# Front of a routed recurrent block: routing first on every engine, the slot table read and converted by GpSimd, two places for u and for B's rows

**Profiler page.** One profiled execution on the slowest core, in us unless ns is written; L12 is line 12 of the kernel. 1 busy time (PEld: TensorE's weight loads), 2 busy tenths in 40 slices (PEclk: granted clock), 3 DMA queues, 4 the chain that ended last, 5 costly groups with the idle time before them and its releaser, 6 DMA issues. The chain is left out here.

```text
span 2035.3 us, 29262 instructions
## 1 busy us (share of the span) xinstructions
PE 1859.4 (91%) x8968; PEld 1453.9 (71%) x8968; DVE 1854.6 (91%) x2009; ACT 1225.0 (60%) x1790; POOL 1292.3 (63%) x615
## 2 busy tenths in 40 slices
PE   6788659999999999999999999999999999999940
PEld 3322248888788878887888888888888888888830
DVE  6598579889998999899989998999899999999899
ACT  3547677556655665566556665657555755665543
POOL 1088536667766776678667866786678667866630
PEclk9998779999999999999999999999999999999975
DMA  9147554335412451235213511451136212621296
GB/s 311 67 52 96 148 197 142 116 122 155 108 63 73 146 118 62 72 135 107 79 62 124 124 62 62 150 124 62 62 124 147 66 62 103 173 76 64 100 355 245
DMA packets 84901, 240.06 MB, mean 118 GB/s; under 512 B 12736, under 2 KB 13632, under 8 KB 72512
## 3 DMA queue, kind: packets, MB, share of 16 engines
q1 hardware_dynamic: 68160, 205.14, 30.4%
q0 software_dynamic: 16384, 33.63, 9.0%
q10 hardware_dynamic: 256, 0.26, 0.1%
HBM read 170.45 MB, written 68.55 MB: 117 GB/s over the span
## 5 line engine op out<-in xcount | busy, mean ns | idle before, releaser
L1183 DVE TENSOR_TENSOR_SCAN a_sb<-a_sb,state,ub_sb 128x512 f32<-128x512 f32 x512 | 895.0, 1788 | 10.0 <-issue 6.3
L1092 POOL TENSOR_TENSOR ub_sb<-u_sb,brow_sb 128x1024 f32<-128x1024 f32 x256 | 629.8, 2461 | 401.6 <-DVE a_sb L1183 398.8
L824 PE MATMUL pm<-xTh,w1l 128*128 128x512 f32 x1024 | 423.1, 413 | 6.9 <-POOL w1l L1077 5.5
L824 PE MATMUL pm<-w2h,hl 128*128 128x512 f32 x1024 | 422.8, 413 | 0.1
L826 PE MATMUL pm<-w2h,hh 128*128 128x512 f32 x1024 | 401.8, 392 | 0.0
L826 PE MATMUL pm<-xTh,w1h 128*128 128x512 f32 x1024 | 401.7, 392 | 0.0
L825 PE MATMUL pm<-w2l,hh 128*128 128x512 f32 x1024 | 398.5, 389 | 0.0
L825 PE MATMUL pm<-xTl,w1h 128*128 128x512 f32 x1024 | 398.1, 389 | 0.0
L1154 DVE SCALAR_TENSOR_TENSOR s_acc_keep<-pt,ct_keep,s_acc_keep 128x512 f32<-128x512 f32 x480 | 353.4, 737 | 19.6 <-PE pt L856 18.9
L971 ACT ACTIVATE a_sb<-delta_sb,neg_a_keep 128x512 f32<-128x512 f32 x512 | 330.9, 715 | 6.7
L856 PE MATMUL pt<-ident_keep,a_sb 128*128 128x128 f32 x2048 | 306.3, 272 | 5.6 <-DVE a_sb L1183 5.5
(11 more groups left out here) (163 smaller groups left out, 1962.2 us busy)
## 6 DMA issues: line engine op xcount, KB each, us to landing
raw_keep<-in_w SPq DMA_DIRECT2D x64, 1024.0 KB, 7.2
brow_sb<-b_chunks SPq DMA_DIRECT2D x128, 256.0 KB
moe_rows<-zeros SPq DMA_DIRECT2D x8, 1280.0 KB, 6.4
xn_rows<-xn_sb SPq DMA_DIRECT2D x8, 1024.0 KB, 9.3
delta_chunks<-ln_sb SPq DMA_DIRECT2D x8, 1024.0 KB
u_chunks<-u_now_sb SPq DMA_DIRECT2D x16, 512.0 KB
delta_sb<-delta_chunks SPq DMA_DIRECT2D x8, 1024.0 KB, 7.3
u_sb<-u_chunks SPq DMA_DIRECT2D x16, 512.0 KB, 3.9
```

The costliest lines, as they stand in the source:

```text
L824: pe.matmul(out, sl, mh, start=start, stop=False)
L1092: pool.tensor_tensor(ub[:, h], u[:, 2 * h:2 * h + 2, :], brow[:, m % 2:m % 2 + 1, :].to_broadcast([P, 2, CH]), ALU.mult).then_inc(s_["bmul ...
L1183: op = dve.tensor_tensor_scan(abuf[:, m, 2 * h + k, :], abuf[:, m, 2 * h + k, :], ub[:, h, k, :], state[:, ds(col, 1)], ALU.mult, ALU.add)
```

**Timings so far.**

| what | value |
|---|---|
| median of 3 runs | 2051.39 us (2039.24 to 2051.54) |
| the profiled execution's own time | 2037.07 us |
| its span | 2035.3 us |
| TensorE busy, mean granted clock | 1859.4 us (91%), 0.963 |
| VectorE busy | 1854.6 us (91%) |
| ScalarE busy | 1225.0 us (60%) |
| GpSimd busy | 1292.3 us (63%) |
| first instruction of the main loop | 275.8 us |

**Computes.**

```python
xn = _layernorm(x)
# recurrence
x_conv = silu(conv1d(xn, conv_w, 4 taps) + conv_b)
proj = x_conv @ xproj_w.T                      # 128 + 16 (B) + 16 (C)
delta = softplus(proj[..., :128] @ dtproj_w.T + dtproj_b)
h_t = exp(delta * A) * h_{t-1} + delta * B * x_conv
s = einsum('btdn,btn->btd', h_all, C) + xn * D_param
# experts
scores = softmax(xn @ wg); gate_vals, idx = top_k(scores, 2)
pos = cumsum of one_hot(idx) per expert; valid = pos < 1024
disp[idx, pos] += xn
eo = gelu(disp @ fc1_w + fc1_b) @ fc2_w + fc2_b
y = sum over the 2 picks of gate * eo[idx, pos]
return x + s * silu(y)
```

**Modification.**

- The exponential of the scores and the negated decay's exponential come first in ScalarE's second part, ahead of the silus. TensorE counts the masks around the first projection, in banks of `pT` instead of `pC`.
- The halo columns of a chunk are copied by one instruction after the four blocks, not by one after each; the logits' matmul no longer waits for them, and the next turn waits for all of the chunk before.
- VectorE normalises chunk 0 before it measures chunk 1.
- The slot table is read through GpSimd's DMA queue instead of SyncE's, and GpSimd makes the row indices, the indices for the adds and the gates; VectorE did that after its fifth chunk.
- `u_now` has two places (in the space of `xn`, free by then), `bcrows` two, each with its own semaphores.

```diff
-        bcrows = sb("bcrows_sb", [2 * N, CH])
+        bcrows = sb("bcrows_sb", [2 * N, 2, CH])
-        u_now = sb("u_now_sb", [P, KT, CH])
+        u_now = xn
...
+        def copied(ch):
+
+            return KT * ch + sum((c + 1) % CPB != 0 for c in range(ch))
...
                 for n, h in enumerate(HALVES):
                     sp.wait_ge(s_["u_done"], 2 * ch + n + 1)
                     apart(sp, s_["sp_at"])
-                    sp.dma_start(dr.u[ch, :, h], u_now[:, h]).then_inc(s_["u_out"], 16)
-
-            for ch in range(NCH - 4):
-                store_du(ch)
-            sp.wait_ge(s_["scattered"], 16 * 2 * NT)
-            sp.dma_start(filled[:], dr.slots[0:TRASH].rearrange("(e p j) k -> p e j k", p=P, j=TILES)).then_inc(s_["table"], 16)
-            for ch in range(NCH - 4, NCH):
+                    sp.dma_start(dr.u[ch, :, h], u_now[:, ch % 2, h]).then_inc(s_[f"u_out{ch % 2}"], 16)
+
+            for ch in range(NCH):
                 store_du(ch)
...
             def turn(ch):
                 pe.wait_ge(s_["normed"], ch + 1)
+                if ch > 0:
+                    pe.wait_ge(s_["xT_copied"], copied(ch))
                 for kt in range(KT):
-                    if ch > 0:
-                        pe.wait_ge(s_["xT_copied"], KT * (ch - 1) + kt + 1)
...
             def logits_T(ch):
-                pe.wait_ge(s_["xT_copied"], KT * ch + KT)
+                pe.wait_ge(s_["xT_copied"], copied(ch) + KT)
...
-                if ch == 3:
-                    pe.wait_ge(s_["placed"], 2)
...
+            def count(s):
+                pe.wait_ge(s_["masks"], s + 1)
+                for k, w in enumerate((tri, ones)):
+                    mm = pe.matmul(pT[:, s, k * NT * E:(k + 1) * NT * E], w[:], mask[s][:].rearrange("p t e -> p (t e)"), start=True, stop=True)
+                mm.then_inc(s_["counted"], 1)
...
             convolve(0)
             convolve(1)
+            pe.wait_ge(s_["xT_copied"], copied(NCH))
+            count(0)
             project(0)
+            count(1)
             turn_c(0)
+            pe.wait_ge(s_["tallied"], 2)
             widen_dt(0)
-
-            pe.wait_ge(s_["silu"], 2 * KT)
-            for s in range(2):
-                pe.wait_ge(s_["masks"], s + 1)
-                if s == 1:
-                    pe.wait_ge(s_["tallied"], 1)
...
                 for kt in range(KT):
                     act.wait_ge(s_["xT"], KT * ch + kt + 1)
-                    op = act.activation(xnT[:, ch, kt, HALO:], pT[:, kt, :], ACT.Copy)
-                    if (ch + 1) % CPB != 0:
-                        op = act.activation(xnT[:, ch + 1, kt, 0:HALO], pT[:, kt, CH - HALO:], ACT.Copy)
-                    op.then_inc(s_["xT_copied"], 1)
+                    act.activation(xnT[:, ch, kt, HALO:], pT[:, kt, :], ACT.Copy).then_inc(s_["xT_copied"], 1)
+                if (ch + 1) % CPB != 0:
+                    act.activation(xnT[:, ch + 1, :, 0:HALO], pT[:, :, CH - HALO:], ACT.Copy).then_inc(s_["xT_copied"], 1)
...
-                if ch > 0:
-                    act.wait_ge(s_["b_out"], 16 * ch)
-                act.activation(bcrows[:], pX[0:2 * N, 1, :], ACT.Copy).then_inc(s_["bc_rows"], 1)
+                if ch >= 2:
+                    act.wait_ge(s_[f"b_out{ch % 2}"], 16 * (ch // 2))
+                act.activation(bcrows[:, ch % 2, :], pX[0:2 * N, 1, :], ACT.Copy).then_inc(s_["bc_rows"], 1)
...
+            act.activation(keep["neg_a"][:].rearrange("p n k -> p k n"), chan[:, :, C_ALOG:], ACT.Exp).then_inc(s_["neg_a"], 1)
+            act.wait_ge(s_["shifted"], 1)
+            act.activation(rt[1][:], rt[0][:], ACT.Exp).then_inc(s_["exped"], 1)
             silu(0)
+            silu(1)
             copy_projection(0)
             store_b(0)
-            silu(1)
             copy_ct(0)
-            act.wait_ge(s_["shifted"], 1)
-            act.activation(rt[1][:], rt[0][:], ACT.Exp).then_inc(s_["exped"], 1)
-            act.activation(keep["neg_a"][:].rearrange("p n k -> p k n"), chan[:, :, C_ALOG:], ACT.Exp).then_inc(s_["neg_a"], 1)
             copy_z(0)
...
+            pool.wait_ge(s_["scattered"], 16 * 2 * NT)
+            pool.dma_start(filled[:], dr.slots[0:TRASH].rearrange("(e p j) k -> p e j k", p=P, j=TILES)).then_inc(s_["table"], 16)
+            pool.wait_ge(s_["table"], 16)
+            apart(pool, s_["pool_at"])
+            pool.tensor_scalar(keep["row"][:, 0:E], filled[:, :, :, 0], float(S - 1), None, ALU.min).then_inc(s_["indexed"], 1)
             pool.wait_ge(s_["indexed"], 1)
...
+            pool.tensor_copy(keep["add_row"][:, 0], vacant[:, 0, :, 0])
+            pool.tensor_copy(keep["add_row"][:, 1:], filled[:, :, :, 0])
+            pool.tensor_copy(keep["gate"][:], filled[:, :, :, 1])
+            pool.tensor_scalar(keep["row"][:, E], vacant[:, 0, :, 0], float(S - 1), None, ALU.min).then_inc(s_["indexed"], 1)
             pool.wait_ge(s_["first_rows"], 16 * TILES)
+            pool.wait_ge(s_["indexed"], 2)
...
             measure(0)
-            for ch in range(NCH):
+            norm(0)
+            measure(1)
+            for ch in range(1, NCH):
...
-                if ch > 0:
-                    dve.wait_ge(s_["u_out"], 32 * ch)
+                if ch >= 2:
+                    dve.wait_ge(s_[f"u_out{ch % 2}"], 32 * (ch // 2))
+                else:
+                    dve.wait_ge(s_[f"xn_out{ch}"], 16 * NCH // 2)
                 for n, h in enumerate(HALVES):
                     dve.wait_ge(s_["delta"], 2 * ch + n + 1)
-                    dve.tensor_tensor(u_now[:, h], ln[:, h], xnT[:, ch, h, HALO:], ALU.mult).then_inc(s_["u_done"], 1)
+                    dve.tensor_tensor(u_now[:, ch % 2, h], ln[:, h], xnT[:, ch, h, HALO:], ALU.mult).then_inc(s_["u_done"], 1)
...
-                if ch == NCH - 4:
-
-                    dve.wait_ge(s_["table"], 16)
-                    dve.tensor_copy(keep["add_row"][:, 0], vacant[:, 0, :, 0])
-                    dve.tensor_copy(keep["add_row"][:, 1:], filled[:, :, :, 0])
-                    dve.tensor_copy(keep["gate"][:], filled[:, :, :, 1])
-                    dve.tensor_scalar(keep["row"][:, E], vacant[:, 0, :, 0], float(S - 1), None, ALU.min)
-                    dve.tensor_scalar(keep["row"][:, 0:E], filled[:, :, :, 0], float(S - 1), None, ALU.min).then_inc(s_["indexed"], 1)
-            dve.wait_ge(s_["indexed"], 1)
```

More of the change, by code:

```diff
@@ L149, in front @@
             lgT lgT_copied lg lg_copied route shifted exped diag conv_pe masks counted tallied placed defaults scattered table
-            indexed halo taps silu proj dtin bc_rows b_out dt dt_read absz expz
-            lnz rounded dropped soft delta u_done delta_out u_out neg_a ct ct_copied first_rows first_weight
+            indexed halo taps silu proj dtin bc_rows b_out0 b_out1 dt dt_read absz expz
+            lnz rounded dropped soft delta u_done delta_out u_out0 u_out1 neg_a ct ct_copied first_rows first_weight
             pe_at act_at dve_at sp_at pool_at""")
@@ L207, in _ @@
             sp.wait_ge(s_["delta_out"], 16 * NCH)
-            sp.wait_ge(s_["u_out"], 32 * NCH)
+            for u in range(2):
+                sp.wait_ge(s_[f"u_out{u}"], 32 * NCH // 2)
         @block.tensor
@@ L237, in turn_logits @@
                 mm.then_inc(s_["lg"], 1)
-            turn(0)
-            for ch in range(NCH):
[L241 to L244, removed]
             def convolve(ch):
@@ L273, in turn_c @@
                 for tb in range(TPC):
-                    mm = pe.transpose(pX[:, 1, tb * 2 * N:(tb + 1) * 2 * N], bcrows[:, tb * P:(tb + 1) * P], ident[0:2 * N, 0:2 * N])
+                    mm = pe.transpose(pX[:, 1, tb * 2 * N:(tb + 1) * 2 * N], bcrows[:, ch % 2, tb * P:(tb + 1) * P], ident[0:2 * N, 0:2 * N])
                 mm.then_inc(s_["ct"], 1)
@@ L282, in widen_dt @@
                     pe.matmul(pT[:, kt, :], dtprojT[:, kt * P:(kt + 1) * P], dtin[:], start=True, stop=True).then_inc(s_["dt"], 1)
+            def count(s):
[3 more added lines that the diff above has]
+                mm.then_inc(s_["counted"], 1)
+            turn(0)
+            for ch in range(NCH):
+                logits_T(ch)
+                if ch + 1 < NCH:
+                    turn(ch + 1)
+                turn_logits(ch)
             pe.wait_ge(s_["consts"], 16 * len(consts))
@@ L288, in _ @@
             convolve(1)
+            pe.wait_ge(s_["xT_copied"], copied(NCH))
+            count(0)
             project(0)
+            count(1)
             turn_c(0)
+            pe.wait_ge(s_["tallied"], 2)
             widen_dt(0)
-            pe.wait_ge(s_["silu"], 2 * KT)
-            for s in range(2):
-                pe.wait_ge(s_["masks"], s + 1)
-                if s == 1:
-                    pe.wait_ge(s_["tallied"], 1)
-                for k, w in enumerate((tri, ones)):
-                    mm = pe.matmul(pC[:, 1, k * NT * E:(k + 1) * NT * E], w[:], mask[s][:].rearrange("p t e -> p (t e)"), start=True, stop=True)
-                mm.then_inc(s_["counted"], 1)
```

(17 more changed lines are left out.)

**Forecast.** VectorE was taken to pace the front until 275.8 us, with GpSimd's chain as second path. Both would end at about 238 us, some 38 us gained with the main loop untouched: 2,012 us, range 1,996 to 2,030.

**Effect.** The edit saved 1.5% of the run time.

The changed kernel took 2015.07 us (median of 4 runs, 2014.28 to 2016.42) against 2046.85 us before (4 runs, 2039.24 to 2051.54). The ratio is 0.9849, with a 95% interval of 0.9811 to 0.9887: some 1.5% faster. Two executions in this study, one of the kernel before (2087.03 us) and one with two places for delta (2050.36 us), were in a slower state of the chip and are left out of every comparison.

What follows compares the result with a forecast made beforehand.

Steps and rivals of the forecast that it cites:

- a front 38 us shorter: Before the main loop: both paths end close together at about 238 us instead of 275.8, a gain of some 38 us.
- the chain could start some 21 us earlier: GpSimd's first scatter: some 18 us earlier from the exponential, less a table load and counts wait, and some 3 from the norms.
- The three waits of VectorE: Front, behind the norms: idle 19.2 us for the exponential, 13.7 for u's stores, 9.1 for the slot table; nearly all lost.
- 8 us of new waits: Front: with VectorE 35 us earlier, ScalarE and TensorE make it wait here and there; 8 us taken back.
- the sum (42 and 3, less 8): VectorE's path in the front: 42.0 us of waits, some 3 us from first norm and halo copies, less 8 us taken back.
- the length of GpSimd's chain: Front, second path: 143 us from first scatter to last gather, plus about 3 us for the table through GpSimd's queue.
- the two paths: Front: VectorE's work and GpSimd's chain from scatters to gathers, both said to end close together at about 238 us.
- the smaller danger: Front: scatters packed tighter against stores of u and delta still end near 232 us; only some 15 us won.
- The feared loss: Main loop: TensorE granted a lower clock after fewer front pauses; 2% over 1,760 us is 35 us, giving about 2,050 us.

**Why the prediction was right about the time, and wrong about the front.**

The forecast was 2,012 us, in a range of 1,996 to 2,030, from a front 38 us shorter. The kernel took 2015.07 us against 2046.85 us before, but the traces show a front only 21.8 us shorter (main loop at 275.77 us before, at 254.00 us after). That the time came out so near the forecast was in part luck. The 38 us had been worked out on the trace of one execution of 2037.07 us, but were taken off a median of 2051.39 us; taken off that execution they would have given 1,999 us. Two errors met: the gain in the front was put 16 us too high for the traced execution, and that execution was 7 to 17 us quicker than most runs of the kernel before. In all eight traces of this study the part from the main loop's first instruction to the end takes 1757.8 to 1759.5 us, so the slower runs probably had a longer front; none of them was traced.

- **The main cause of the gain is that ScalarE takes the exponential of the scores ahead of its silus**, with TensorE's counts of the masks moved up behind it. VectorE had waited 19.2 us for the exponential, and now waits 0.5 us. The routing and with it the first scatter moved from 104.57 to 84.92 us. With that one order put back the changed kernel took 2034.89 us, 19.8 us more; with that order alone the kernel before took 2024.59 us, against 2051.11 us beside it, though over runs from 2014.52 to 2034.81 us. The forecast said that the chain could start some 21 us earlier (18 us from the exponential and 3 us from the norms); it was 19.65 us. The exponential's part came as forecast, at 18.7 us; that of the norms was 1.0 us, for VectorE's first instruction of the routing began at 69.97 us before and at 68.99 us after.
- **The three waits of VectorE did go**, as forecast: 19.2 us for the exponential (0.5 us are left), 13.7 us for u's stores, 9.1 us for the table; and so did ScalarE's 10.9 us for B's rows. The step that put 8 us of new waits in their place was too low. Delta kept one place; ScalarE waited 17.7 us for its stores (11.7 us before), and VectorE waited 14.9 us (4.3 before) and 8.0 us (none before) for ScalarE. VectorE's last work moved from 270.9 to 241.3 us, 29.6 us and not the 37 us of the sum (42 and 3, less 8), and this was not what ended last.
- **The step that failed is the length of GpSimd's chain** of scatters, table, gathers and hand-over, one of the two paths that the forecast had end together near 238 us. It was sized as 143 us from the first scatter to the last gather, by the trace of before, and 3 us for the table through GpSimd's queue, with 7 to 11 us more to a main loop at 238 to 242 us. It measured 155.3 us (84.92 to 240.19 us), and 13.8 us more to the main loop at 254.0. Of the 11.8 us by which it outgrew the kernel before, 10.4 us lie between the first scatter and the table's read: 127.9 us before, 138.4 us after. So the smaller danger that the forecast named, scatters stretched by the stores, came true in part.
- **The hand-over held a piece that had been hidden.** After the last gather landed (247.5 us), GpSimd's drain took 6.03 us. The kernel before had the same drain (5.95 us, from 254.1 us), under VectorE's work, which lasted until 270.9 us. The change brought it onto the path.
- **That GpSimd ends last in the changed kernel was shown three ways.** With only four of the eight gathers the main loop began 7.0 us earlier and the kernel took 2007.37 us, though VectorE ended 0.8 us later. With only 32 of the 64 scatters the kernel took 1992.73 us and the main loop began at 232.82 us. With two places for delta VectorE ended 4.3 us earlier, sat idle for 27.4 us, and the kernel took 2018.66 us: nothing was gained. The lead of GpSimd is small: in the changed kernel VectorE's stores were done only 6.0 us before it, so a shorter chain alone gains little more than that (7.0 us with half the gathers), and the 22.3 us of the halved scatters came because VectorE ended 13.3 us earlier as well.
- **The places for u and B's rows** can't be priced by a median here. With one place each the changed kernel took 2025.25 us, but over runs from 2012.30 to 2034.31 us; the kernel with two places had all 4 runs within 2.2 us. What the table's move to GpSimd is worth by itself was not tried. With the order of the exponential put back, all the rest of the change together gained some 15 us (2034.89 us against 2050.2 us beside it).
- **The feared loss did not come.** TensorE's mean granted clock was 0.968 after and 0.963 before, and from the main loop's first instruction to the end the traces have 1758.7 and 1759.5 us.

What stays open is how much of the scatters' time is due to the stores beside them. The traces agree in the main with such a cause: the 64 scatters were through after some 104 us where the stores of three chunks of delta and u went out beside them (the exponential first in the kernel before), and the table was read after 128 us with four chunks (kernel before), 138 us with six (changed kernel) and 154 us with seven (two places for delta). But with one place each for u and B's rows it was 157 us with six and the delta of a seventh, and a longer stretch takes in more stores by itself, so this is no proof. The other way round, halving the scatters cut the wait for delta's stores from 17.7 to 6.4 us. The Trainium skill, "DMA: Bandwidth & Descriptors", section "Issuing engines are not separate DMA queues", says that transfers issued by different engines run on the same 16 DMA engines and interleave; that scatters and stores slow each other agrees with it. Each kernel was profiled once, so the spread within one kernel was seen in its times alone.

**What to carry to other kernels.**

When a change frees the engine that ends last, add up the second path to the very end: the landing of its last transfer and the drain of its engine, which stayed out of sight while they were hidden. Issue early whatever starts a long chain of small indirect transfers, even at the cost of other work on a busy engine, and do not expect the chain to keep its length when other transfers move beside it: here it went from 127.9 to 138.4 us. And take the size of a gain from several timed runs: one profiled execution can be the quickest of its kernel.

**What was not expected of the hardware.**

- GpSimd's drain at the end of the front took 6.03 us after the last gather had landed in the changed kernel (5.95 us in the kernel before, 5.71 us with half the gathers, 3.42 us with half the scatters). It is neither in the busy time nor in the timeline's rows; the rows show only the others' idle time.
- From the first of 64 scatters of 128 entries of 8 bytes to the table's read it took 127.9 us (before), 138.4 us (changed), 133.3 us (exponential late), 136.3 us (half the gathers), 153.6 us (two places for delta) and 156.9 us (one place for u and B), and 77.5 us for 32 of them. The table's read began 10.4 us (before) and 11.6 to 24.4 us (the others) after GpSimd had finished issuing. With only the exponential moved in the kernel before, the scatters were through some 104 us after the first.
- In the changed kernel two single scatters held GpSimd for 17.12 and 11.31 us, where the others take 1 to 2 us; in the kernel before the two such scatters took 14.85 and 9.04 us. In both the first of them was the 22nd.
